# Three units of weights quantised in the attention by GpSimd alone instead of ScalarE and GpSimd together

## The chip, the cores and the metric

The kernel runs on one core of a Trainium2 chip. The metric is the device time of one execution in microseconds (us). The engines of the core are TensorE (PE), VectorE (DVE), ScalarE (ACT), GpSimd (POOL) and SyncE (SP, which issues the DMAs here). They run at the same time and are ordered only by semaphores.

## The reference

Input x is 2 x 512 tokens of width 512. Four layers follow, each as x = x + layer(layernorm(x)):

1. attention with 32 query heads and 8 key/value heads of width 16, with rotary embedding and a full softmax over 512 keys;
2. a feed-forward layer, silu(x W1) * (x W2), then W3, with hidden width 1376. The weights W1, W2 and W3 are quantised and dequantised first: every 64 weights in a row are divided by their largest magnitude, each quotient is replaced by the nearest of 16 code values, and the result is multiplied by that magnitude again:

```python
absmax = jnp.max(jnp.abs(flat), axis=1, keepdims=True)
normalized = flat / jnp.where(absmax == 0, 1.0, absmax)
bounds = (NF4_CODE[:-1] + NF4_CODE[1:]) * 0.5
idx = jnp.searchsorted(bounds, normalized)
return (NF4_CODE[idx] * absmax).reshape(shape)
```

3. a selective state-space scan over 1024 channels with 16 states each;
4. a base matmul plus a routed low-rank part, two of 16 experts per token.

What matters here is that a code is found with 15 comparisons, one for each bound, and that code 7 is 0.0.

## The kernel before

**Quantising.** A unit of weights is a tile of 128x1024 f32: either 128 rows of W1 and of W2 together, or two blocks of 128 columns of W3. The code of a weight is built as a sum over the 15 bounds (`EDGES`) of the distance between neighbouring codes (`STEPS`). Three units are quantised early, during the attention (`EARLY`: rows 0 of W1 and W2, and the first two pairs of W3); the others (`LATE`) in the feed-forward stage, by ScalarE and VectorE.

For an early unit and a bound i, called a level step here, ScalarE's `sign(s)` (line 1143) computes Sign(scale * w + bias) into `EMARK`, and `signs` (line 1163) scales it by STEPS[i]/2 into `ETERM` (or, for i = 0, into the accumulator `EACC`, with a constant). `sign(s + 1)` is issued ahead of the scaling of s. GpSimd's `sums` (line 997) adds the term to the accumulator; the last of a unit's 14 additions writes the codes over the weights. There are 45 level steps in all. The semaphores are `e_term` (a term is written) and `e_add` (an addition is done); `ETERM` and `EMARK` have two buffers each. VectorE uses the results after the attention: `scale_codes` waits for e_add 14 and `w3_finish_early` (line 732) for e_add 42.

**The attention's order.** The attention has 16 groups (2 batches x 8 key/value heads). The loops of all engines run over n from -3 to 16 and t from 0 to 3, so a pair (n, t) is a slot. In a slot of group n

- TensorE issues, four at a time, the score rows of group n+2 (line 1417, needed for the row maxima), the score columns of group n (line 1435), the probabilities times values of the slot before (`values`, line 1446), and in t = 0 to 2 the transposes of the stacked queries and keys of group n+3 (line 1408). In t = 1 it also transposes the maxima of group n+1 (`turn_max`, line 1425), in t = 3 it transposes an output;
- VectorE takes the row maxima of group n+2 (line 639), evacuates the transposes (line 646) and, in t = 0 behind the first maximum, finishes group n-2 (lines 658, 660 and 664, the last an addition of two SBUF tiles into X);
- ScalarE computes two exponentials of 128x1024 (line 1126), and between them the level steps of the slot and, in t = 1, the copy of the maxima (line 1187); in t = 0 it evacuates an output (line 1196);
- GpSimd does one of four parts of `stack(n+4)` (lines 1011 to 1028: split queries and keys in bf16 parts), then the level steps of the slot, and at the end of a group `split_max(n+2)` (lines 1035 and 1037), which waits for all maxima of group n+2;
- SyncE, after the copy of the maxima, issues eight small DMAs (line 432) that put them under the queries of group n+1.

`early(slot)` tells how many level steps are issued before a slot: the slots are numbered 4 * (n + 3) + t, and 45 steps are laid evenly over the first 72. Every engine works strictly in the order in which its instructions are written. A score row may be written only when the maximum of the one two before it has been read, and a pair of score columns only when the exponentials of the slot before have read their banks. Behind the last slot GpSimd does `rstd(1)` for the next layernorm and then what is left of the sums, and ScalarE goes on with the signs of the late units (line 1175).

Of the kernel before, what the change touches and what calls it, by code (L numbers as in the profile page):

```python
# [17 lines left out]
ALU = mybir.AluOpType  # L18
ACT = mybir.ActivationFunctionType
# [5 lines left out]
TS_ = S // P  # L25
EC = E // P
BANK = 512
# [5 lines left out]
NG = NB * KV  # L33
# [6 lines left out]
EDGES_N = 15  # L40


W12, W3 = range(2)
PAIRS = [tuple(range(p, min(p + 2, NH))) for p in range(0, NH, 2)]
EARLY = [(W12, 0), (W3, 0), (W3, 1)]
LATE = [(W12, h) for h in range(1, NH)] + [(W3, k) for k in range(2, len(PAIRS))]
EARLY_STEPS = EDGES_N * len(EARLY)
# [84 lines left out]
EDGES = (NF4[:-1] + NF4[1:]) * np.float32(0.5)  # L132
STEPS = NF4[1:] - NF4[:-1]


def sign_args():

    out = []
    for e in EDGES:
        up = np.nextafter(e, np.float32(np.inf))  # L140
        for s in (1.5, 1.25, 1.125, 1.75, 1.0625, 1.875, 1.375, 1.625):
            c = np.float32(-float(e) * s)
            for c in (c, np.nextafter(c, np.float32(-1e9)), np.nextafter(c, np.float32(1e9))):
                if float(e) * s < -float(c) < float(up) * s:
                    break
            else:
                continue
            break
        else:
            raise AssertionError("no scale separates the edge")  # L150
        out.append((s, float(c)))
    return out


SIGNS = sign_args()
# [40 lines left out]
def build(nc, x, cst, wqkv, bqkv, w1, w2, w3, w_in, conv, wx, lnw, wdt, acol, w_out, base_w, base_b, lora_a, lora_b, out):  # L196
    ctx = ExitStack()
    with ctx:
# [4 lines left out]
        def at(off, n, rows=P):  # L203
            return arena[0:rows, off:off + n]
# [4 lines left out]
        def bank(b, n=1, rows=P):  # L209
            return psum[0:rows, b * BANK:(b + n) * BANK]  # L210
# [6 lines left out]
        const = lambda name, rows=P: C[0:rows, CONSTS[name][0]:CONSTS[name][0] + CONSTS[name][1]]  # L217
# [8 lines left out]
        R0 = small + 144 + 1024  # L226
# [36 lines left out]
        AM3 = at(39460, 4 * 86).rearrange("p (q n) -> p q n", q=4)  # L263
        AMX = at(39804, 172).rearrange("p (g b) -> p g b", g=4)
        EACC = [at(39976, 2 * BANK), at(R0 + 11008, 2 * BANK)]
        EMARK = at(R0, 4 * BANK).rearrange("p (k n) -> p k n", k=2)
        W3F = at(41000, 4 * HF)
        W3R = at(41000, 4 * HF).rearrange("p (j r h) -> p j r h", j=2, r=2)
        W3G = at(41000, 4 * HF).rearrange("p (g h) -> p g h", g=4)
# [3 lines left out]
        ETERM = at(o, 4 * BANK).rearrange("p (k n) -> p k n", k=2); o += 4 * BANK  # L273
# [66 lines left out]
        am_done, w3_v, e_term, e_add, w3_dq, w3_tr, w3_ev, mark_done = (  # L340
            sem(n) for n in ("am_done", "w3_v", "e_term", "e_add", "w3_dq", "w3_tr", "w3_ev", "mark_done"))
        edge_done = [sem("edge_done_a"), sem("edge_done_b")]
        nf_v, dq_done, dq_tr, dq_ev, gu_ps, silu_done, ht_done, y_ps, x_ffn = (
            sem(n) for n in ("nf_v", "dq_done", "dq_tr", "dq_ev", "gu_ps", "silu_done", "ht_done", "y_ps", "x_ffn"))
# [35 lines left out]
        V, A, G_, T = nc.vector, nc.scalar, nc.gpsimd, nc.tensor  # L380
        ht_rows = lambda h: min(P, HF - h * P)
        SLOT = lambda n, t: TS_ * (n + 3) + t
        early = lambda slot: min(max(0, slot) * EARLY_STEPS // SLOT(NG - 1, 0), EARLY_STEPS)
        adds_after = lambda s: (EDGES_N - 1) * (s // EDGES_N) + s % EDGES_N

        def codes(unit):

            m, k = unit
            if m == W12:
                return WR[0:ht_rows(k), k % RING]  # L390
            lo = PAIRS[k][0] * P
            return W3G[:, :, lo:lo + sum(ht_rows(p) for p in PAIRS[k])]

        def like(buf, unit):

            m, k = unit
            if m == W12:
                return buf[0:ht_rows(k)].rearrange("p (w e) -> p w e", w=2)
            n = sum(ht_rows(p) for p in PAIRS[k])
            return buf[:, 0:4 * n].rearrange("p (g h) -> p g h", g=4)  # L400
# [6 lines left out]
        STEP_SUM = float(np.float32(float(NF4[0]) + float(STEPS.astype(np.float64).sum()) / 2))  # L407
# [566 lines left out]
        def _(pool):  # L974
            own = Steps(pool, pool_step)

            def rstd(k):
                for half in range(2):
                    pool.wait_ge(ln_var, 2 * k + half + 1)
                    G_.tensor_tensor(RSTD[:, TS_ * half:TS_ * half + TS_], VARE[:, TS_ * half:TS_ * half + TS_],  # L980
                                     const("mhalf"), ALU.pow).then_inc(ln_rstd, 1)

            pool.wait_ge(ld_const, 16)
            rstd(0)

            def sums(lo, hi):

                for s in range(lo, hi):
                    u, i = divmod(s, EDGES_N)
                    if i:  # L990
                        k = adds_after(s)
                        pool.wait_ge(e_term, s + 1)
                        if k > 1:
                            pool.wait_ge(e_add, k - 1)
                        acc = like(EACC[u % 2], EARLY[u])
                        dst = codes(EARLY[u]) if i == EDGES_N - 1 else acc
                        G_.tensor_tensor(dst, acc, like(ETERM[:, s % 2], EARLY[u]), ALU.add).then_inc(e_add, 1)  # L997

            def stack(g, part):

# [49 lines left out]
            s0 = early(SLOT(NG, TS_))  # L1050
            rstd(1)
            sums(s0, EARLY_STEPS)
            rstd(2)

# [37 lines left out]
            for q in range(NQ):  # L1092
                k, p = q // PER, q % PER
# [8 lines left out]
        def _(act):  # L1102
            own = Steps(act, act_step)
# [23 lines left out]
                             bank(2 + 2 * q, 2).rearrange("p (j t) -> p j t", j=2), ACT.Exp, scale=HD ** -0.5)\  # L1127
                 .then_inc(exp_done, 1)

            made = {}  # L1130

            def sign(s):

                u, i = divmod(s, EDGES_N)
                unit = EARLY[u]
                if s == 0:
                    act.wait_ge(nf_v, 2)
                if i == 0 and unit[0] == W3:
                    act.wait_ge(w3_v, 2)
                if s >= 2:  # L1140
                    act.wait_ge(e_term, s - 1)
                src = codes(unit)
                made[s] = own.step(A.activation(like(EMARK[:, s % 2], unit), src, ACT.Sign, scale=float(SIGNS[i][0]),
                                                bias=const("edge_bias", src.shape[0])[:, i:i + 1]))

            def signs(lo, hi):

                for s in range(lo, hi):
                    u, i = divmod(s, EDGES_N)
                    if s == 0:  # L1150
                        sign(0)
                    if s + 1 < EARLY_STEPS:
                        sign(s + 1)
                    own.wait(made[s])
                    if i == 0:
                        dst = EACC[u % 2]
                        if u >= 2:
                            act.wait_ge(e_add, (EDGES_N - 1) * (u - 1))
                    else:
                        dst = ETERM[:, s % 2]  # L1160
                        if s >= 3:
                            act.wait_ge(e_add, adds_after(s - 2))
                    A.activation(like(dst, EARLY[u]), like(EMARK[:, s % 2], EARLY[u]), ACT.Copy,  # L1163
                                 scale=float(STEPS[i]) / 2, bias=0.0 if i else STEP_SUM).then_inc(e_term, 1)

            def mark(t):

                u, i = ORDER[t]
                unit = LATE[u]
                if i == 0 and unit[0] == W12:  # L1170
                    act.wait_ge(nf_v, unit[1] + 2)
                if t >= NMARK:
                    act.wait_ge(edge_done[ORDER[t - NMARK][0] % 2], 2 * (TURN[t - NMARK] + 1))
                src = codes(unit)
                A.activation(like(MARK[:, t % NMARK], unit), src, ACT.Sign, scale=float(SIGNS[i][0]),  # L1175
                             bias=const("edge_bias", src.shape[0])[:, i:i + 1]).then_inc(mark_done, 1)

            for n in range(-3, NG + 1):
                for t in range(TS_):
                    if 0 <= n < NG:  # L1180
                        exps(TS_ * n + t, 0)
                    signs(early(SLOT(n, t)), early(SLOT(n, t) + 1))
                    if t == 1 and 0 <= n + 1 < NG:
                        act.wait_ge(mt_tr, n + 2)
                        if n + 1 >= 2:
                            act.wait_ge(ld_rows, ROWS_LD * n)
                        A.activation(MTS[0:2 * REP, (n + 1) % 2, :], bank(7)[0:2 * REP].bitcast(BF16)[:, 0:S], ACT.Copy)\
                         .then_inc(mt_ev, 1)
                    if 0 <= n < NG:
                        exps(TS_ * n + t, 1)  # L1190
                    if t == 0:
                        if n >= 1:
                            act.wait_ge(pv_done, TS_ * n)
                            if n >= 3:
                                act.wait_ge(et_tr, n - 2)
                            A.activation(OS[:, (n - 1) % 2, :], bank(6), ACT.Copy).then_inc(os_ev, 1)

            signs(early(SLOT(NG, TS_)), EARLY_STEPS)
            for t in range(2):
                mark(t)  # L1200
            evac_ln(1)
# [129 lines left out]
            for q in range(1, NQ):  # L1331
                k, p = q // PER, q % PER
# [432 lines left out]
```

## Time and profile before

| | before |
|---|---|
| median of 3 runs | 1342.33 us (1336.53 to 1342.41) |
| profiled execution, its own time | 1339.05 us |
| span from first to last instruction | 1337.3 us |
| mean granted clock of TensorE | 0.943 |
| busy, share of the span: PE, DVE, ACT, POOL | 86%, 83%, 60%, 44% |

The span is what the trace covers; the execution's own time is 1.75 us longer. The attention lies between about 70 and 356 us of the span, the feed-forward layer from there to about 670 us, and scan and routed layer behind it. A busy share is a mean over stages with different limits: GpSimd, for one, is idle through the whole feed-forward layer and nearly full in the scan. So the stage itself has to be read, in windows and in the order of time.

### The profile page before, as it was taken

What the parts mean: (1) busy time and instruction counts of PE and PEld (TensorE: products, weight loads), DVE (VectorE), ACT (ScalarE), POOL (GpSimd) and SP (SyncE); (2) the same over time, 40 slices, a digit from 0 to 9 for tenths busy, and PEclk for the clock granted to TensorE, in tenths of its full rate; (3) what the DMA queues carried; (4) which work ended last, traced back from release to release, by engine and by line L of the source; (5) the groups of instructions that cost most, each with busy time, mean ns of one, the idle gap of its engine ahead of it and who ended that gap; (6) DMA issues with size and microseconds to landing.
All of it is one profiled execution on the core that took longest, in us unless ns stands there. A gap on an engine that the chain in (4) does not pass through costs nothing. (4 is left out here: it accounts for less than half of the span.)

```text
span 1337.3 us, 12176 instructions
## 1 busy us (share of the span) xinstructions
PE 1154.6 (86%) x3736; PEld 497.9 (37%) x3736; DVE 1115.0 (83%) x1284; ACT 796.6 (60%) x991; POOL 582.7 (44%) x454
## 2 busy tenths in 40 slices
PE   6869888888668798898889988889988989998998
PEld 3423333332233343343334332333333333346443
DVE  6877888887699999999867798999999999994311
ACT  1047888888698878898512567566655665551100
POOL 0265566664200000000000188998999997980000
PEclk9958999999888999998899999999999999997999
DMA  7000000000001000011000600100161020110000
GB/s 274 1 1 1 2 2 2 1 2 2 16 0 32 26 22 13 0 56 22 1 18 0 254 8 9 41 9 16 52 216 40 16 102 8 39 45 1 9 24 32
DMA packets 30993, 47.26 MB, mean 35 GB/s; under 512 B 8369, under 2 KB 16817, under 8 KB 30673
## 3 DMA queue, kind: packets, MB, share of 16 engines
q1 hardware_dynamic: 30928, 46.47, 10.2%
q8 instruction: 32, 0.52, 0.2%
q14 instruction: 33, 0.26, 0.1%
HBM read 44.10 MB, written 2.23 MB: 35 GB/s over the span
## 5 line engine op out<-in xcount | busy, mean ns | idle before, releaser
L1087 POOL TENSOR_TENSOR arena<-arena 128x1024 f32<-128x1024 f32 x128 | 300.2, 2359 | 44.2 <-DVE arena L864 43.2
L864 DVE TENSOR_TENSOR_SCAN arena<-psum,arena 128x1024 f32<-128x1024 f32 x128 | 290.2, 2278 | 2.4 <-POOL arena L1074 2.4
L1621 PE MATMUL psum<-arena 128*128 128x512 f32 x512 | 253.6, 610 | 16.5 <-POOL arena L1087 15.9
L1309 ACT ACTIVATE psum<-arena 128x512 f32<-128x512 f32 (+1 forms) x256 | 166.3, 682 | 155.1 <-DVE arena L864 154.2
L1175 ACT ACTIVATE arena<-arena 128x1024 f32<-128x1024 f32 (+2 forms) x210 | 224.0, 1107 | 50.3 <-DVE arena L708 37.5
L708 DVE SCALAR_TENSOR_TENSOR arena<-arena 128x1024 f32<-128x1024 f32 (+2 forms) x182 | 207.2, 1190 | 0.0
L639 DVE TENSOR_REDUCE arena<-psum 128x1 f32<-128x512 f32 x256 | 169.8, 685 | 41.5 <-PE psum L1417 39.1
L1531 PE MATMUL psum<-arena 128*128 128x512 f32 (+1 forms) x352 | 166.4, 634 | 15.9 <-ACT arena L1210 15.9
L980 POOL TENSOR_TENSOR arena<-arena 128x4 f32<-128x4 f32 x8 | 8.7, 1086 | 377.3 <-DVE arena L532 377.3
L1621 PEld LDWEIGHTS psum<-arena 128*128 128x128 f32 x512 | 95.6, 194 | 158.5 <-issue 107.2
L1126 ACT ACTIVATE arena<-psum 128x1024 f32<-128x1024 f32 x128 | 126.1, 1022 | 39.1 <-PE psum L1435 39.0
L997 POOL TENSOR_TENSOR arena<-arena 128x1024 f32<-128x1024 f32 x42 | 98.9, 2354 | 106.8 <-ACT arena L1163 106.5
L850 DVE TENSOR_TENSOR arena<-psum,arena 128x1024 f32<-128x1024 f32 x96 | 116.3, 1212 | 3.9 <-PE psum L1594 2.7
L1417 PE MATMUL psum<-arena 96*128 96x512 bf16 x256 | 104.1, 414 | 14.2 <-DVE arena L639 13.6
L1531 PEld LDWEIGHTS psum<-arena 128*128 128x128 f32 (+1 forms) x352 | 70.2, 202 | 108.9 <-issue 88.6
L1516 PE MATMUL psum<-arena 128*128 128x512 f32 (+1 forms) x176 | 83.8, 629 | 11.7 <-issue 8.9
L1435 PE MATMUL psum<-arena 98*128 98x512 bf16 x256 | 77.9, 387 | 15.8 <-ACT arena L1126 13.7
L1074 POOL TENSOR_TENSOR arena<-arena 128x1024 f32<-128x1024 f32 x32 | 75.4, 2356 | 0.1
L1446 PE MATMUL psum<-arena 128*32 128x512 f32 x512 | 69.0, 610 | 0.1
L1634 PE MATMUL psum<-arena 128*128 128x512 f32 x128 | 65.5, 593 | 2.0 <-DVE arena L833 2.0
L970 DVE TENSOR_TENSOR arena<-arena,psum 128x512 f32<-128x512 f32 x8 | 5.5, 688 | 74.0 <-PE psum L1723 74.0
L1108 ACT ACTIVATE arena<-psum 128x512 f32<-128x512 f32 x32 | 18.7, 597 | 77.7 <-PE psum L1373 77.2
(151 smaller groups left out, 1549.6 us busy)
## 6 DMA issues: line engine op xcount, KB each, us to landing
arena<-rows SPq DMA_DIRECT2D x32, 512.0 KB, 7.5
arena<-w SPq DMA_DIRECT2D x20, 256.0 KB, 3.0
arena<-w_in SPq DMA_DIRECT2D x16, 256.0 KB, 2.8
arena<-w_out SPq DMA_DIRECT2D x4, 1024.0 KB, 5.6
arena<-w SPq DMA_DIRECT2D x1, 2752.0 KB, 18.3
arena<-x SPq DMA_DIRECT2D x2, 1024.0 KB, 9.0
arena<-arena SPq DMA_DIRECT2D x128, 1.0 KB, 1.7
arena<-w_in SPq DMA_DIRECT2D x1, 2048.0 KB, 8.4
```

The lines of the kernel that those rows point to most:

```text
L639: V.tensor_reduce(MX[:, g % 2, t, j:j + 1], bank(n % 2), AXX, ALU.max, negate=True).then_inc(max_read, 1)
L708: V.scalar_tensor_tensor(acc, mark, step, acc, ALU.mult, ALU.add).then_inc(done, 2)
L850: V.tensor_tensor(DB[:, r % 2], bank(0).unsqueeze(1).broadcast_to([P, 2, S]), BR[:, 2 * p:2 * p + 2, :], ALU.mult)\
L864: V.tensor_tensor_scan(HF_[:, q % HN, :], bank(2 + 2 * (q % 2), 2), db.rearrange("p n t -> p (n t)"), 0.0, ALU.mult, ALU.add).then_inc(sca ...
L997: G_.tensor_tensor(dst, acc, like(ETERM[:, s % 2], EARLY[u]), ALU.add).then_inc(e_add, 1)
L1087: G_.tensor_tensor(G[q % GN], HF_[:, q % HN, :], CR[:, 2 * p:2 * p + 2, :].rearrange("p n t -> p (n t)"), ALU.mult)\
L1126: A.activation(PR[:, step % 3, 2 * q:2 * q + 2, :], bank(2 + 2 * q, 2).rearrange("p (j t) -> p j t", j=2), ACT.Exp, scale=HD ** -0.5)\
L1175: A.activation(like(MARK[:, t % NMARK], unit), src, ACT.Sign, scale=float(SIGNS[i][0]), bias=const("edge_bias", src.shape[0])[:, i:i + 1]) ...
L1309: A.activation(psum[:, at_ + h:at_ + S], D[k % 2][:, h:S], ACT.Exp, scale=AC[:, NS * (k % DC) + n:NS * (k % DC) + n + 1]).then_inc(da_done, 1)
L1417: T.matmul(bank(n % 2), QT[0:KROWS, g % 4, j, t * P:t * P + P], QT[0:KROWS, g % 4, REP, :], start=True, stop=True).then_inc(max_ps, 1)
L1531: mm = T.matmul(bank(2 + 2 * w + b)[0:n], DQT[:, h % 2, w, c, 0:n], XNT[:, c, b * S:b * S + S], start=(c == 0), stop=(c == EC - 1))
L1621: mm = T.matmul(bank(YS), ident, G[q % GN][:, h * S:h * S + S], start=False, stop=(p == PER - 1 and h == 1))
```

## The change

ScalarE's `sign` and `signs` are removed with their calls and the buffer `EMARK`. GpSimd's `sums` makes the terms itself. For each bound it issues one tensor_scalar that compares the weights with the bound and multiplies the 0 or 1 by the distance: for i < 7 "less or equal" with -STEPS[i], for i >= 7 "greater" with STEPS[i], so that the sum starts from code 7, 0.0, and no constant is added. The bound is `EDGES[i]` as it stands. The addition of level i-1 (`add_level`) is issued behind the comparison of level i. The 42 additions, their shapes and the assignment of steps to slots stay. The waits for `nf_v` and `w3_v` (weights are divided) move from ScalarE to GpSimd.

```diff
+            def add_level(u, i):
+                acc, k = like(EACC[u % 2], EARLY[u]), (EDGES_N - 1) * u + i
+                if i > 1:
+                    pool.wait_ge(e_add, k - 1)
+                dst = codes(EARLY[u]) if i == EDGES_N - 1 else acc
+                pool.wait_ge(e_term, EDGES_N * u + i + 1)
+                G_.tensor_tensor(dst, acc, like(ETERM[:, i % 2], EARLY[u]), ALU.add).then_inc(e_add, 1)
+
             def sums(lo, hi):
                 for s in range(lo, hi):
                     u, i = divmod(s, EDGES_N)
-                    if i:
-                        k = adds_after(s)
-                        pool.wait_ge(e_term, s + 1)
-                        if k > 1:
-                            pool.wait_ge(e_add, k - 1)
-                        acc = like(EACC[u % 2], EARLY[u])
-                        dst = codes(EARLY[u]) if i == EDGES_N - 1 else acc
-                        G_.tensor_tensor(dst, acc, like(ETERM[:, s % 2], EARLY[u]), ALU.add).then_inc(e_add, 1)
+                    if s == 0:
+                        pool.wait_ge(nf_v, 2)
+                    if i == 0 and EARLY[u][0] == W3:
+                        pool.wait_ge(w3_v, 2)
+                    if u and i < 3:
+                        pool.wait_ge(e_add, (EDGES_N - 1) * u)
+                    elif i >= 3:
+                        pool.wait_ge(e_add, (EDGES_N - 1) * u + i - 2)
+                    op, step = (ALU.is_le, -float(STEPS[i])) if i < 7 else (ALU.is_gt, float(STEPS[i]))
+                    dst = like(ETERM[:, i % 2] if i else EACC[u % 2], EARLY[u])
+                    G_.tensor_scalar(dst, codes(EARLY[u]), float(EDGES[i]), step, op, ALU.mult).then_inc(e_term, 1)
+                    if i >= 2:
+                        add_level(u, i - 1)
+                    if i == EDGES_N - 1:
+                        add_level(u, i)
...
             for n in range(-3, NG + 1):
                 for t in range(TS_):
                     if 0 <= n < NG:
                         exps(TS_ * n + t, 0)
-                    signs(early(SLOT(n, t)), early(SLOT(n, t) + 1))
...
-            signs(early(SLOT(NG, TS_)), EARLY_STEPS)
             for t in range(2):
                 mark(t)
             evac_ln(1)
```

## Rows read from the trace of the kernel before

**Rows 1.** Windows: length, busy PE, PEld, DVE, ACT, POOL (instructions), clock, DMA.

```profile
110.00:330.00 220.00, 190.61 (x1240) 70.43 (x1238) 184.38 (x297) 185.55 (x206) 136.14 (x201) 1.00 0.01 2
...
380.00:600.00 220.00, 186.18 (x470) 85.09 (x469) 218.33 (x238) 188.84 (x198) 0.00 (x0) 0.93 0.06 19
```

**Rows 2.** Timeline of PE, line 1446: start, length, instruction.

```profile
191.01 1.07 PE L1446 MATMUL psum<-arena 128*32 128x512 f32 x8
...
194.98 1.07 PE L1446 MATMUL psum<-arena 128*32 128x512 f32 x8
...
198.20 1.06 PE L1446 MATMUL psum<-arena 128*32 128x512 f32 x8
...
202.14 1.06 PE L1446 MATMUL psum<-arena 128*32 128x512 f32 x8
...
207.10 1.06 PE L1446 MATMUL psum<-arena 128*32 128x512 f32 x8
...
210.38 1.06 PE L1446 MATMUL psum<-arena 128*32 128x512 f32 x8
...
214.48 1.07 PE L1446 MATMUL psum<-arena 128*32 128x512 f32 x8
...
218.29 1.07 PE L1446 MATMUL psum<-arena 128*32 128x512 f32 x8
```

**Rows 3.** Instruction groups of ACT: count, busy us, mean ns, idle before, releaser.

```profile
L1126 ACT ACTIVATE arena<-psum 128x1024 f32<-128x1024 f32 x128 | 126.1, 1022 | 39.1 <-PE psum L1435 39.0
...
L1143 ACT ACTIVATE arena<-arena 128x1024 f32<-128x1024 f32 x45 | 51.4, 1144 | 0.2
L1163 ACT ACTIVATE arena<-arena 128x1024 f32<-128x1024 f32 x45 | 47.2, 1049 | 3.0 <-POOL arena L997 3.0
```

**Rows 4.** Timeline of DVE, slot t=0 of group 6, and past the attention.

```profile
201.69 1.37 DVE L664 TENSOR_TENSOR arena<-arena 128x256 f32<-128x256 f32 x1
202.99 2.63 DVE L639 TENSOR_REDUCE arena<-psum 128x1 f32<-128x512 f32 x4
205.53 0.68 DVE L646 COPY arena<-psum 96x1024 bf16<-96x1024 bf16 x1
...
355.84 0.42 DVE L664 TENSOR_TENSOR arena<-arena 128x256 f32<-128x256 f32 x1
```

**Rows 5.** Instruction groups of POOL, whole span.

```profile
L997 POOL TENSOR_TENSOR arena<-arena 128x1024 f32<-128x1024 f32 x42 | 98.9, 2354 | 106.8 <-ACT arena L1163 106.5
...
L1021 POOL COPY arena<-arena 128x256 bf16<-128x256 bf16 x48 | 17.3, 400 | 0.0
...
L1024 POOL COPY arena<-arena 128x64 bf16<-128x64 bf16 x48 | 9.4, 237 | 0.0
...
L1011 POOL CAST arena<-arena 128x320 bf16<-128x320 f32 x16 | 7.2, 452 | 25.0 <-DVE arena L574 24.9
```

**Rows 6.** Timeline of POOL in group 5: split_max and the stack's parts.

```profile
186.65 0.39 POOL L1035 CAST arena<-arena 128x16 bf16<-128x16 f32 x1
...
189.19 0.79 POOL L1018 TENSOR_TENSOR arena<-arena 128x320 bf16<-128x320 f32 x1
...
194.70 1.08 POOL L1021 COPY arena<-arena 128x256 bf16<-128x256 bf16 x3
...
196.84 0.24 POOL L1028 COPY arena<-arena 128x64 bf16<-128x64 bf16 x1
```

**Rows 7.** Timeline: one group's eight DMAs, the attention's end; then landing time.

```profile
207.49 5.19 SPq L432 DMA_DIRECT2D arena<-arena  x8
...
330.27 1.06 PE L1446 MATMUL psum<-arena 128*32 128x512 f32 x8
...
344.30 1.07 PE L1446 MATMUL psum<-arena 128*32 128x512 f32 x8
...
367.60 2.49 DVE L732 TENSOR_TENSOR arena<-arena 128x512 f32<-128x512 f32 x4
...
arena<-arena SPq DMA_DIRECT2D x128, 1.0 KB, 1.7
```

More of the change, by code:

```diff
@@ L265, in build @@
         EACC = [at(39976, 2 * BANK), at(R0 + 11008, 2 * BANK)]
-        EMARK = at(R0, 4 * BANK).rearrange("p (k n) -> p k n", k=2)
         W3F = at(41000, 4 * HF)
@@ L383, in build @@
         early = lambda slot: min(max(0, slot) * EARLY_STEPS // SLOT(NG - 1, 0), EARLY_STEPS)
-        adds_after = lambda s: (EDGES_N - 1) * (s // EDGES_N) + s % EDGES_N
         def codes(unit):
@@ L1128, in exps @@
                  .then_inc(exp_done, 1)
[L1130 to L1164, printed above, removed]
             def mark(t):
```

## The prediction, as put on record

> **What bounds the kernel now.** I read the windows view first, to see which engine is full where the change acts. In the attention's steady part, 110 to 330 us, no engine is full: TensorE 190.6 of 220 us, ScalarE 185.6, VectorE 184.4, GpSimd 136.1, granted clock 1.00, while from 380 us on VectorE is busy 218.3 of 220 [rows 1]. So the stage behind the attention starts when the attention ends and then runs at VectorE's pace. A shorter attention moves everything behind it by the same amount; a faster ScalarE behind it would be worth nothing.
>
> Averages don't say what ends a step. The timeline of TensorE does: in each slot (a group n of heads has four, t = 0 to 3) it issues `values` once, on line 1446, so the distance of two such rows is one slot. By the schedule, 45 level steps lie over 72 slots (the step falls where 0.625 x slot passes a whole number): even groups have one in t = 0, 2 and 3, odd groups in t = 1 and 3. The distances [rows 2], a slot's own running from its `values` to the next:
> - group 5 (odd): t=1 3.97 with a level step, t=2 3.22 without, t=3 3.94 with
> - group 6 (even): t=0 4.96 with, t=1 3.28 without, t=2 4.10 with, t=3 3.81 with
>
> The pattern repeats from group 1 to 12 within 0.1 us, so t=1 and t=2 cost 3.97 to 4.10 with a step and 3.22 to 3.28 without. ScalarE explains it: a step is one Sign (1144 ns) and one Copy (1049 ns), 45 of each, and with two exponentials of 1022 ns that is 4.24 us, less about 0.1 us for every instruction that starts before the last one has ended [rows 3]. Slot t=0 is long for another reason: VectorE has the end of a group there. Its L664 took 1.37 us beside a GpSimd addition, against 0.42 us alone, then four maxima in 2.63 us and an evacuation of 0.68 us [rows 4]. In steady groups without a step in t=0 that slot was just as long, so ScalarE isn't what ends it.
>
> **What is removed.** 45 x (1.144 + 1.049) = 98.7 us of ScalarE's work. Most of it isn't on the path; what it is worth is read from the slots:
> - t=1 has a step in 7 groups (1, 3 to 13): (4.01 - 3.29) x 7 = 5.0 us
> - t=2 in 7 groups (0, 2 to 12): (4.09 - 3.22) x 7 = 6.1 us
> - t=3 in all 14, so no free one is to be seen. VectorE needs about 2.6 + 0.35 us there, TensorE about 3.2 (its slots t=1, t=2 at 3.22 to 3.28 hold the same matmuls). I take 3.2 against 3.87: 0.67 x 13 = 8.7, and 0.3 for group 13
> - t=0: nothing. L664 may get shorter or longer, see below
>
> Sum 20.1 us; a group goes from 16.1 to 4.95 + 3.28 + 3.22 + 3.2 = 14.65 us. Below that it can't go far: 16 maxima at 0.66 us, evacuations of 0.68, 0.68 and about 0.35, and L664 with what stands ahead of it, 1.4 to 2, are 13.5 to 14 us of VectorE [rows 4].
>
> The tail: group 14 has no maxima any more, and its four slots took 344.30 - 330.27 = 14.0 us [rows 7], with exponentials and signs back to back on ScalarE. Without signs the next limit is the transfer of the maxima for group 15: `turn_max` in the second slot, about 2.1 us into the group if a slot is 2 us, its copy about 0.6, eight DMA issues 5.2, landing 1.7 [rows 7], and 0.9 to the next `values`: 10.5 us. That saves 3.5 us.
>
> **What is added, on GpSimd.** 45 tensor_scalar instructions of 128x1024 f32; the 42 additions stay (2354 ns each [rows 5]). Before, GpSimd stood 106.8 us idle ahead of its additions, waiting for ScalarE's Copy [rows 5]; that idle time is the cover. Whether it suffices hangs on X, the time of one tensor_scalar, which no row shows. GpSimd can't run ahead: at each group's end it waits in `split_max` for VectorE's last maximum, and `split_max` and the next `stack` are queued behind its level steps. So its work of a group has to fit in the group:
> - `split_max` and `stack` parts 0 and 1: 186.65 to 189.98, 3.3 us; parts 2 and 3: 194.70 to 197.08, 2.4 us [rows 6]; together 5.7
> - 2.5 steps a group of (2.36 + X), since a comparison waits for the addition just before it
>
> That is 5.7 + 5.9 + 2.5 X = 11.6 + 2.5 X. It fits in 14.65 us if X is under 1.22 us. Bounds of X: below, one-input instructions of GpSimd, copies of 64 elements in 238 ns and 256 in 400 ns, a cast of 320 in 452 ns [rows 5]: 0.18 us + 0.84 ns an element, 1.04 us for 1024. Above, the two-input addition of the same size, 2.36 us. A tensor_scalar reads one tensor, which is what separates the two kinds of rows, so I take 1.04 to 1.2 us: a group's work is 14.2 to 14.6 us. Even groups have three steps, 5.7 + 3 x 3.4 = 15.9 us, and end 1.3 us late; odd ones (12.5 us) give it back. The lateness costs nothing up to about 3 us: `split_max` could follow the last maximum at once, and `turn_max`, which waits for it, comes a whole slot t=0 later, about 5 us [rows 2].
>
> A rule speaks against this value. The Trainium skill (GPSIMD Engine Reference, § Performance versus the Vector engine) gives about 1.8 cycles an element at 1.2 GHz as the best for a tight loop, and a body of three or more operations as bound by its slots. By it X would be an estimated 1.54 us and the sum that of the first rival below; no row here shows a one-input arithmetic instruction on this engine, and the copies' 0.84 ns is better than it.
>
> **The edges.** Before group 0, GpSimd waits for ScalarE's first Copy (part of the 106.8 us); the first comparisons fall in that gap, and the next `stack` has to wait for TensorE's transposes of the one two before. No loss. After the last `split_max` 3 comparisons and 4 additions remain, 12.5 us; VectorE asks for them only in its L732 at 367.60, some 38 us after the last maximum [rows 7]. Covered, with X = 2.36 too. L664 shares something with GpSimd's instructions [rows 4]; the engine was adding there already, so I put the change at 0, within -0.5 to +1.0 us a group. The next that is late is VectorE, in t=0.
>
> **Sum.** 20.1 + 3.5 = 23.6 us. Against the profiled execution (1339.05 us, span 1337.3) that is 1315.5; the median of the runs is 3.3 us above it and gives 1318.7. I forecast 1318.
>
> **Rivals.**
> - GpSimd paces the attention, but mildly: X from 1.25 to 1.75. At 1.54 a group is 11.6 + 3.85 = 15.45 us, so 0.65 x 13 + 3.5 = 12 us saved: 1330. For it: two ALU operations, one a comparison. Against it: the copies' rate.
> - The other sign: a tensor_scalar costs what the addition costs, since both are arithmetic loops on the same cores. With X = 2.36 a group is 17.5 us, 1.4 more than now; 13 x 1.4 - 3.5 = 15 us slower: 1357. It turns at X = 1.9, where 11.6 + 2.5 X passes 16.1 + 0.3. `split_max` then comes late, `turn_max` with it, and TensorE stands there. For it: an addition costs 2.3 ns an element, so this engine is far from its copies' rate once it computes. Against: what they wait for may be their second input.
> - Between: X of 1.75 to 2.05, gain and loss cancel: 1340.
> - Sharing: X is small, but GpSimd, now nearly always busy, holds VectorE's L664 a whole addition longer each group, since that waits for a running one to end. 14 x 1.2 = 17 us go back: 1336. Against: with GpSimd on time L664 meets `stack`'s short instructions, not an addition.
>
> **How the numbers follow.** Forecast 0.42, mild pace 0.21, between 0.10, other sign 0.22, sharing 0.05. Within 0.5% (6.7 us) is about what a measurement can't tell from none. Faster: 0.42 + 0.20 = 0.62; slower: 0.22 + 0.02 = 0.24; same 0.14. The likeliest case alone spans 1311 (L664 shorter, t=3 shorter) to 1325. The range for 8 in 10 reaches from 1311 to 1354, near the other-sign case.
>
> **What would show it.** Right: tensor_scalar under 1.25 us; `values` 3.2 to 3.3 us apart in every t=1, 2 and 3, 14.2 to 14.9 a group; ScalarE waiting for TensorE's scores; TensorE not waiting for GpSimd. GpSimd's busy time grows by 45 X, about 50 us. The stage from 380 us on keeps its length. Wrong: `turn_max` or the stack's transposes waiting for GpSimd's L1035 or L1028 counterparts; groups at 11.6 + 2.5 X; L664 above 2 us; or a t=3 that stays at 3.9, which would mean that something other than ScalarE held it.

## The result: 57 us slower, and the profile after

The changed kernel takes 1399.38 us (median of 4 runs, 1396.86 to 1403.64), the kernel before 1342.37 us on the same chip. The ratio is 1.0438 with a 95% interval of 1.0396 to 1.0481: 4.4% slower, where 1318 us was forecast, and beyond the end of the range (1354 us). The profiled execution has a span of 1400.0 us.

Groups of GpSimd's instructions over the whole span, after (columns: line, engine, operation, shapes, count, busy us, mean ns, idle time before and its releaser; they answer to [rows 5]):

```profile
L1007 POOL TENSOR_SCALAR arena<-arena 128x1024 f32<-128x1024 f32 x45 | 163.5, 3634 | 3.6
L991 POOL TENSOR_TENSOR arena<-arena 128x1024 f32<-128x1024 f32 x42 | 98.7, 2350 | 3.1
```

The new tensor_scalar takes 3634 ns, 1.5 times the addition that stood as the upper bound, and the additions no longer wait for anyone: 3.1 us of idle time instead of 106.8. GpSimd has become the engine of this stage. The windows view says the same (columns as in [rows 1]; the first window lies in the attention, the second, as long as the one of before, in the feed-forward stage):

```profile
130.00:373.00 243.00, 188.95 (x1103) 70.96 (x1095) 157.78 (x261) 105.56 (x120) 233.71 (x221) 0.85 0.01 1
...
440.00:660.00 220.00, 184.77 (x468) 84.50 (x467) 218.33 (x237) 188.57 (x198) 0.00 (x0) 0.92 0.06 20
```

GpSimd is busy 233.7 of 243 us in the attention. The feed-forward stage has VectorE busy 218.33 of 220 us, to the hundredth what it was: in this stretch VectorE sets the pace as before, and nearly all of the loss lies ahead of it.

Who waits, from 60 to 400 us, after (engine, line, waited for: total us, times, longest):

```profile
PEld psum L1401 <- POOL arena L1051: 52.1, 13, 6.3
PE psum L1401 <- POOL arena L1051: 43.6, 13, 5.4
...
PE psum L1384 <- POOL arena L1042: 12.7, 4, 4.8
```

L1401 is `turn_max` and L1051 the end of `split_max`; L1384 transposes a stack and L1042 ends one. TensorE stands for GpSimd in both places, most of all for the late maxima. The timeline of TensorE shows where in a group, after, group 5's end and group 6 (lines of `values`, L1422, and `turn_max`, L1401; rows of other lines are left out):

```profile
229.93 1.06 PE L1422 MATMUL psum<-arena 128*32 128x512 f32 x8
...
233.23 1.06 PE L1422 MATMUL psum<-arena 128*32 128x512 f32 x8
...
238.97 0.59 PE L1401 MATMUL psum<-arena 128*8 128x128 bf16 x4 [2.21 <-POOL arena L1051]
240.03 1.94 PE L1422 MATMUL psum<-arena 128*32 128x512 f32 x8
```

The slot t=3 ahead of it is 3.30 us (229.93 to 233.23): without ScalarE's step it is as short as forecast. Slot t=0 is 6.8 us instead of 4.96, because `turn_max` waited. From group 1 to 12, slots t=2 and t=3 are 3.22 and 3.29 us; t=0 is 4.7 to 16.7 and t=1 3.3 to 5.8 us. After such a wait the `values` matmuls take 1.94 us in place of 1.06 at first, and the granted clock of the window is 0.85 against 1.00 before: TensorE, having stood, runs for a while at the lower of its two levels. That part hides in GpSimd's time, since GpSimd is the one waited for.

GpSimd's own timeline, after, in group 6:

```profile
238.42 0.20 POOL L1049 CAST arena<-arena 128x16 bf16<-128x16 f32 x1
238.70 0.22 POOL L1051 TENSOR_TENSOR arena<-arena 128x16 bf16<-128x16 f32 x1
...
240.27 3.63 POOL L1007 TENSOR_SCALAR arena<-arena 128x1024 f32<-128x1024 f32 x1
243.98 2.35 POOL L991 TENSOR_TENSOR arena<-arena 128x1024 f32<-128x1024 f32 x1
```

A level step is 3.71 + 2.30 = 6.0 us, and 2.5 of them with the 5.7 us of stack and `split_max` make 20.7 us a group. The `values` of slot t=0 start at 153.7 us in group 2 and at 356.0 in group 12: 20.2 us a group. The 0.5 us between the two is a small over-count: these ten groups hold 25 comparisons but only 23 additions, since a unit of 15 comparisons needs 14 additions.

Where the 57 us come from, by the first `values` of a stage: the attention's first is at 117.9 us instead of 110.99 (+6.9, `turn_max` waited 4.6 and 3.2 us in the groups ahead of it); that of slot t=0 of group 14, where no maxima are left, at 392.0 instead of 330.27 [rows 7] (+54.8 more); the last at 410.9 instead of 352.3 (3.1 given back, as the tail needs no signs). Sum +58.6 us by the end of the attention. The two profiled executions differ by 62.7 us as a whole (1401.79 against 1339.05), the medians by 57.0. The other 4.1 us arose behind the attention, where the change does nothing. What made them isn't shown; executions of one kernel differ by as much, and the profiled one of before was itself 3.3 us under the median.

### The profile page after: what moved, and what is told of

Read it like the earlier page. It is cut to its first block and busy times, and to the rows that moved or that the text cites. A ratio compares the mean times of both kernels' runs of the same rounds, so it can differ in the third digit from the quotient of the medians.

```text
span 1400.0 us, 12088 instructions
## 1 busy us (share of the span) xinstructions
PE 1181.3 (84%) x3736; PEld 508.6 (36%) x3736; DVE 1110.8 (79%) x1284; ACT 710.1 (51%) x901; POOL 745.4 (53%) x499
## 5 line engine op out<-in xcount | busy, mean ns | idle before, releaser
L1007 POOL TENSOR_SCALAR arena<-arena 128x1024 f32<-128x1024 f32 x45 | 163.5, 3634 | 3.6
L1393 PE MATMUL psum<-arena 96*128 96x512 bf16 x256 | 113.2, 450 | 15.1 <-DVE arena L637 14.5
L1411 PE MATMUL psum<-arena 98*128 98x512 bf16 x256 | 83.8, 414 | 2.0 <-ACT arena L1140 1.1
L1422 PE MATMUL psum<-arena 128*32 128x512 f32 x512 | 76.9, 676 | 0.1
L1393 PEld LDWEIGHTS psum<-arena 96*128 96x128 bf16 x256 | 26.2, 104 | 112.5 <-issue 97.7
```

The costliest lines, as they stand in the source:

```text
L1007: G_.tensor_scalar(dst, codes(EARLY[u]), float(EDGES[i]), step, op, ALU.mult).then_inc(e_term, 1)
L1393: T.matmul(bank(n % 2), QT[0:KROWS, g % 4, j, t * P:t * P + P], QT[0:KROWS, g % 4, REP, :], start=True, stop=True).then_inc(max_ps, 1)
```

## Experiments

What is to be told apart: is the length of one instruction the whole error, so that the rest of the sum (slots, groups, tail, cover) stands; or is there something else in GpSimd's being busy (sharing with VectorE, the late `split_max`, the new order of waits). And why is the instruction so long.

### Which instruction is dear

Each level i of a unit gets its own form. (The edit is shortened here: each form stands on one line with its line number in that kernel, and the semaphore increment is left out. Levels 4 to 6 and 9 to 14 are under the dots.)

```diff
-                    G_.tensor_scalar(dst, codes(EARLY[u]), float(EDGES[i]), step, op, ALU.mult).then_inc(e_term, 1)
+                    if i == 0:  ins = G_.tensor_scalar(dst, src, e, st, ALU.is_gt, ALU.mult)    # L1011
+                    if i == 1:  ins = G_.tensor_scalar(dst, src, e, None, ALU.is_gt)             # L1013
+                    if i == 2:  ins = G_.tensor_scalar(dst, src, st, None, ALU.mult)             # L1015
+                    if i == 3:  ins = G_.tensor_scalar(dst, src, st, e, ALU.mult, ALU.add)       # L1017
...
+                    if i == 7:  ins = G_.tensor_copy(dst, src)                                   # L1025
+                    if i == 8:  ins = G_.tensor_scalar(half(dst), half(src), e, st, ALU.is_gt, ALU.mult)  # L1027
...
```

> The 45 comparisons are replaced by different one-input instructions of GpSimd on 128x1024 f32, three samples of each form (codes are not computed). Only the instruction's own length is asked. Theory A, each of the two ALU operations costs a pass: compare+multiply 3.63 us, one operation alone about 1.9 us (0.18 + half of 3.45), copy 1.04 us. Theory B, the comparison is the dear part: compare alone about 3 us, multiply alone and multiply+add about 1.1 to 1.5 us, max+min the same. Theory C, any tensor_scalar costs 3.63 us whatever it does. By length: 512 columns of compare+multiply 1.9 us if there is no large fixed part, near 3.6 us if it is fixed. Theory D, contention with VectorE holds it: the three samples of one form would differ by more than 0.2 us.

Groups of GpSimd's instructions in that run (one execution; only the lengths are read from it, and from the next one):

```profile
L1033 POOL TENSOR_SCALAR arena<-arena 128x1024 f32<-128x1024 f32 x12 | 43.8, 3649 | 1.0
...
L1011 POOL TENSOR_SCALAR arena<-arena 128x1024 f32<-128x1024 f32 x3 | 10.9, 3640 | 0.0
...
L1015 POOL TENSOR_SCALAR arena<-arena 128x1024 f32<-128x1024 f32 x3 | 8.4, 2815 | 0.3
L1013 POOL TENSOR_SCALAR arena<-arena 128x1024 f32<-128x1024 f32 x3 | 8.4, 2799 | 0.0
...
L1027 POOL TENSOR_SCALAR arena<-arena 128x512 f32<-128x512 f32 x3 | 5.8, 1932 | 0.3
...
L1017 POOL TENSOR_SCALAR arena<-arena 128x1024 f32<-128x1024 f32 x3 | 3.1, 1047 | 0.3
L1025 POOL COPY arena<-arena 128x1024 f32<-128x1024 f32 x3 | 3.1, 1037 | 0.0
```

None of the theories holds as stated. Theory A wanted 1.9 us for one operation alone; it takes 2.8 us. Theory B wanted the comparison to be the dear part; but a multiplication alone takes as long as a comparison alone, 2.8 us, and so do an addition (2785 ns) and a maximum (2771 ns), and max with min (L1033) costs what compare with multiply costs. Theory C wanted one price for all; but the pair multiply, add takes 1047 ns, less than either alone and as little as the copy. Theory D falls because the three samples of each form agree within 0.1 us. The length grows with the columns, 1932 ns for 512: a fixed part of 0.2 us. Other pairs were measured by the same kind of edit:

> As the first run of forms (codes not computed), with other pairs of operations on 128x1024 f32. Known: multiply+add 1.05 us, multiply, add, max or is_gt alone 2.8, is_gt+multiply and max+min 3.65. Theory A, only the pair multiply+add has a fast loop: add+multiply, subtract+multiply, multiply+multiply, add+add all 3.6 us. Theory B, all pairs of add, subtract and multiply are fast: 1.05 us each, and only pairs with a comparison or max are slow. is_gt+add and multiply+is_gt 3.6 us under both. Multiply+add on 512 columns: 0.6 us. The addition of a tile with itself 1.9 us, as the multiplication was, two different inputs 2.36.

Groups of GpSimd's instructions there (L1011 add then multiply; L1013 subtract, multiply; L1015 multiply, multiply; L1017 add, add; L1019 is_gt, add; L1021 multiply, is_gt; L1023 multiply, subtract; L1031 an addition of two different tiles, L1027 of a tile with itself):

```profile
L1017 POOL TENSOR_SCALAR arena<-arena 128x1024 f32<-128x1024 f32 x3 | 11.0, 3653 | 0.3
L1021 POOL TENSOR_SCALAR arena<-arena 128x1024 f32<-128x1024 f32 x3 | 10.9, 3644 | 0.3
L1013 POOL TENSOR_SCALAR arena<-arena 128x1024 f32<-128x1024 f32 x3 | 10.9, 3636 | 0.2
L1023 POOL TENSOR_SCALAR arena<-arena 128x1024 f32<-128x1024 f32 x3 | 10.9, 3633 | 0.3
L1019 POOL TENSOR_SCALAR arena<-arena 128x1024 f32<-128x1024 f32 x3 | 10.9, 3632 | 0.3
...
L1031 POOL TENSOR_TENSOR arena<-arena 128x1024 f32<-128x1024 f32 x3 | 7.0, 2343 | 0.0
L1027 POOL TENSOR_TENSOR arena<-arena 128x1024 f32<-128x1024 f32 x3 | 5.7, 1892 | 0.1
L1015 POOL TENSOR_SCALAR arena<-arena 128x1024 f32<-128x1024 f32 x3 | 3.2, 1083 | 0.3
L1011 POOL TENSOR_SCALAR arena<-arena 128x1024 f32<-128x1024 f32 x3 | 3.1, 1040 | 0.0
```

Three pairs are fast: multiply-add, add-multiply and multiply-multiply, at 1.04 to 1.08 us. Every other pair tried takes 3.63 to 3.65 us whatever the operations are, add-add and subtract-multiply too, so neither theory A nor B fits fully. Where the fast ones come from isn't settled by this; the numbers look like a general loop with a price per operation beside a few special ones, and that reading is only argued: why a single multiplication takes 2.8 us stays open. Contention isn't it: the 45 comparisons of the changed kernel lie within 3628 and 3723 ns, in stretches where VectorE is busy and where it waits.

### Is the length the whole error

```diff
-                    G_.tensor_scalar(dst, codes(EARLY[u]), float(EDGES[i]), step, op, ALU.mult).then_inc(e_term, 1)
+                    G_.tensor_copy(dst, codes(EARLY[u])).then_inc(e_term, 1)
```

> Each comparison is replaced by a plain f32 copy of the same 128x1024 tile (codes are not computed), the order, the waits and the 42 additions stay. So X is what the prediction assumed, about 1.04 us. If X was the only wrong term of the sum: groups 14.2 to 14.9 us, time 1314 to 1323 us, 20 to 27 us faster than before. If GpSimd's nearly constant use of SBUF holds VectorE's last addition of a group (the sharing rival): 1333 to 1340 us, L662 above 2 us in most groups. If GpSimd's work in the attention is harmful whatever X is: above 1342 us.

Measured: 1319.17 us (1313.69 to 1322.43), ratio 0.9819 (0.9783 to 0.9855) to 1342.31 us before. The prediction's own sum for X = 1.04 us gave 1318.7. The copy's row in that run:

```profile
L1007 POOL COPY arena<-arena 128x1024 f32<-128x1024 f32 x45 | 47.8, 1062 | 0.3
```

The groups are 4.7 to 5.1 + 3.29 + 3.22 + 3.29 = 14.5 to 14.9 us, but for groups 3 and 9, whose t=0 took 7.28 and 6.34 us (see the split version below). That the sum is met within 0.5 us is partly luck: these two groups lost 3.7 us, which the sum didn't have, and the attention's first `values` came 2.0 us earlier than before, which it didn't have either.

```diff
+                    part = lambda a: a[:, :, 0:a.shape[2] // (1 if i < 3 else 2)]
-                    G_.tensor_scalar(dst, codes(EARLY[u]), float(EDGES[i]), step, op, ALU.mult).then_inc(e_term, 1)
+                    G_.tensor_scalar(part(dst), part(codes(EARLY[u])), float(EDGES[i]), step, op, ALU.mult).then_inc(e_term, 1)
```

> The comparisons of levels 3 to 14 cover 512 of the 1024 columns (codes are wrong there), the first three of each unit stay whole. X is 1.9 us for 36 of 45 if the time grows with the columns. By group = 11.6 + 2.5 X that is 16.3 us, close to the 16.1 us before: 1338 to 1348 us, no clear change, which is the turning point of the other-sign rival. If the loss comes from something else than GpSimd's length (a wait in the new order, for one), it stays above 1370 us.

Measured: 1346.62 us (1341.28 to 1351.57), ratio 1.0030 (1.0012 to 1.0047). The instruction groups, and `values` in slot t=0 of groups 2 and 12:

```profile
L1008 POOL TENSOR_SCALAR arena<-arena 128x512 f32<-128x512 f32 x36 | 69.9, 1941 | 3.1
L1008 POOL TENSOR_SCALAR arena<-arena 128x1024 f32<-128x1024 f32 x9 | 32.7, 3632 | 0.5
...
140.04 1.06 PE L1423 MATMUL psum<-arena 128*32 128x512 f32 x8
...
312.68 1.06 PE L1423 MATMUL psum<-arena 128*32 128x512 f32 x8
```

The expectation worked with 1.9 us and left out the nine whole comparisons. With them the mean X is 2.28 us, for which 11.6 + 2.5 X gives 17.3 us a group; the ten groups between the two rows took 17.26 us each. The time is 4.3 us above before, while the prediction's sum would give 1.2 x 13 - 3.5 = 12 us for that X. So the turning point lies a little below a mean of 2.28 us. That fits the stated 1.9 roughly and doesn't place it: from this run with the sum's slope of 32.5 us per us of X it is an estimated 2.15 us.

Mean lengths of 1.06, 2.28 and 3.63 us thus give 1319, 1347 and 1399 us, with the same order and the same waits. The length alone makes the sign.

### Throughput or a late split_max

In the changed kernel TensorE waits for `split_max`. That could mean that a long step stands in a bad place in GpSimd's queue.

```diff
                 for t in range(TS_):
...
-                    sums(early(SLOT(n, t)), early(SLOT(n, t) + 1))
+                    if t < TS_ - 1:
+                        sums(early(SLOT(n, t)), early(SLOT(n, t) + 1))
                 if 0 <= n + 2 < NG:
                     split_max(n + 2)
+                sums(early(SLOT(n, TS_ - 1)), early(SLOT(n, TS_ - 1) + 1))
```

> The change, only that the level step of slot t=3 is issued behind split_max instead of ahead of it; GpSimd's work of a group is the same. If GpSimd's work per group sets the pace (11.6 + 2.5 X = 20.7 us), nothing is gained but once, at the start: 1390 to 1402 us. If it is the late split_max, that is the place of the 6 us of the last step in the queue, a group gets up to 6 us shorter: 1330 to 1350 us.

Measured: 1402.12 us (1401.78 to 1402.57), ratio 1.0460 (1.0423 to 1.0496): the upper edge of the first branch, and far from the second. Waits from 105 to 390 us in that run:

```profile
PEld psum L1386 <- POOL arena L1042: 56.4, 12, 8.9
PE psum L1386 <- POOL arena L1042: 52.3, 11, 8.6
```

TensorE now waits for the stack (L1386, its transposes) instead of for the maxima: 52.3 us, where the changed kernel had 39.0 us of `turn_max` in the same stretch. The wait moved and the time stayed, so it's GpSimd's work per group, not the place of one instruction. A reader of the chain alone would have blamed `split_max`.

### What the attention costs without the quantising

The sums of the early units are left out altogether, with VectorE's two waits for them:

```diff
-            dve.wait_ge(e_add, EDGES_N - 1)
...
-            dve.wait_ge(e_add, (EDGES_N - 1) * len(EARLY))
...
             def sums(lo, hi):
...
-                for s in range(lo, hi):
...
+                pass
```

> Neither comparisons nor additions of the three early units, on any engine (their codes are left out; VectorE's two waits for them too). It shows what the attention costs without the quantising at all. If VectorE and TensorE end a group: t=1 to 3 stay at 3.2 to 3.3 us as with GpSimd alone, t=0 falls from 4.95 to about 4.0 us, since L664's counterpart no longer waits for an addition; groups 13.8 us, time 1303 to 1311 us. If t=0 isn't set by that addition: groups 14.7 us, 1316 to 1320 us.

Measured: 1317.86 us (1317.55 to 1319.67), ratio 0.9818 (0.9796 to 0.9840): the second branch. Groups are 4.97 + 3.29 + 3.22 + 3.29 = 14.77 us. Timeline of that kernel in slot t=0 of group 6 (VectorE, GpSimd and TensorE; rows of other lines left out):

```profile
193.24 0.80 POOL L1000 TENSOR_TENSOR arena<-arena 128x320 f32<-128x320 f32 x1
...
193.59 0.73 DVE L662 TENSOR_TENSOR arena<-arena 128x256 f32<-128x256 f32 x1
...
194.24 2.66 DVE L637 TENSOR_REDUCE arena<-psum 128x1 f32<-128x512 f32 x4
...
195.06 0.38 PE L1366 MATMUL psum<-arena 96*128 96x512 bf16 x1 [0.62 <-DVE arena L637]
```

VectorE's addition is down to 0.73 us (it meets the stack's subtraction, which ends at 194.04), yet the slot is as long. The addition starts 0.21 us behind the slot's `values`, at 193.38; before it started 0.45 us ahead of them [rows 2, 4]. From its end to the next `values` it is 4.04 us before and 4.06 us here, so the end of this addition does set the slot; it was 0.64 us shorter and came 0.66 us later. That VectorE had a lead before because ScalarE stretched the slots t=1 to 3 is our reading, and no run isolates it.

So 4.97 us isn't the shortest that slot can be. In group 12 of the same run no stack is left to meet, and the slot is 4.66 us (286.74 - 282.08):

```profile
282.08 1.06 PE L1395 MATMUL psum<-arena 128*32 128x512 f32 x8
...
282.29 0.43 DVE L662 TENSOR_TENSOR arena<-arena 128x256 f32<-128x256 f32 x1
...
286.74 1.06 PE L1395 MATMUL psum<-arena 128*32 128x512 f32 x8
```

The time of 1318 us is what the kernel takes without the quantising; 0.3 us in each of the groups 2 to 11 is VectorE still waiting for GpSimd's stack.

### A version that beats both

ScalarE's slot had room for one of its two instructions: two exponentials and a Sign are 3.0 us. The fast form of GpSimd can do the other, the scaling. ScalarE computes the Signs of a slot again, where it did before, into three buffers (that part of the edit, and the waits, are left out here):

```diff
-                    G_.tensor_scalar(dst, codes(EARLY[u]), float(EDGES[i]), step, op, ALU.mult).then_inc(e_term, 1)
+                    pool.wait_ge(e_mark, s + 1)
+                    G_.tensor_scalar(dst, like(EMARK[:, s % 3], EARLY[u]), float(STEPS[i]) / 2, 0.0 if i else STEP_SUM,
+                                     ALU.mult, ALU.add).then_inc(e_term, 1)
```

> ScalarE makes the Signs of the 45 level steps again (1144 ns each, three buffers), and GpSimd scales them by one tensor_scalar multiply+add (1047 ns in the run of forms) in the place where the change has its comparison (3634 ns); ScalarE's Copies are gone. The whole reference is computed. By the length theory: GpSimd's group is 5.7 + 2.5 x (2.36 + 1.05) = 14.2 us, as in the run with copies (1319.2 us), and ScalarE's slot is 2 x 0.95 + 1.05 = 3.0 us, under the 3.2 us of the others: 1317 to 1323 us, about 22 us faster than before. If a level step on ScalarE costs a slot whatever its length (its place between the exponentials): half or more of the 28 paid slots stay long, 1328 to 1335 us.

Measured: 1322.09 us (1319.63 to 1325.29), ratio 0.9864 (0.9836 to 0.9892). It's the first branch; a level step costs a slot only by its length. Two slots stood out, in group 3 (7.86 us) and group 9 (7.52 us), where units end and a step holds two additions. GpSimd, VectorE and TensorE in group 3:

```profile
148.39 2.36 POOL L993 TENSOR_TENSOR arena<-arena 128x1024 f32<-128x1024 f32 x1
148.41 2.62 DVE L664 TENSOR_TENSOR arena<-arena 128x256 f32<-128x256 f32 x1
...
151.78 0.59 PE L1408 MATMUL psum<-arena 96*128 96x512 bf16 x1 [2.51 <-DVE arena L639]
```

The VectorE addition began 0.02 us behind GpSimd's and ended 0.28 us behind its end; alone it takes 0.42 us [rows 4]. TensorE stood 2.51 us for the maxima behind it. That is the sharing rival, real but in two groups. The last addition of a unit then went behind the next unit's first scaling (shown against the split version, without its waits):

```diff
+                    if u and i == 0:
+                        add_level(u - 1, EDGES_N - 1)
                     if i >= 2:
                         add_level(u, i - 1)
-                    if i == EDGES_N - 1:
+                    if s == EARLY_STEPS - 1:
                         add_level(u, i)
```

> The split version (ScalarE's Signs, GpSimd's multiply+add and additions; whole reference), with the last addition of a unit moved behind the first scaling of the next unit, so that no level step holds two additions. In the split version groups 3 and 9, which hold the ends of units 0 and 1, have a slot t=0 of 7.9 and 7.5 us instead of 4.97, with VectorE's L664 held 2.6 us by GpSimd's additions. If the pair of additions is the cause, both fall to 5 us or a little above and the time is 4 to 6 us shorter than the split version: 1316 to 1319 us. If it is only GpSimd's load by group (three steps in even groups), they stay where they are and the time is 1320 to 1323 us.

Measured: 1318.31 us (1316.27 to 1319.96), ratio 0.9825 (0.9807 to 0.9842), 23.7 us faster than before and 81 us faster than the change. Against the split version it is 3.8 us by the medians, and the two intervals touch; the slots carry this step. `values` on TensorE at group 3, split version first, then this one with VectorE's and GpSimd's instructions:

```profile
148.21 1.06 PE L1437 MATMUL psum<-arena 128*32 128x512 f32 x8
156.07 1.06 PE L1437 MATMUL psum<-arena 128*32 128x512 f32 x8
```

```profile
148.16 1.06 PE L1441 MATMUL psum<-arena 128*32 128x512 f32 x8
148.37 0.43 DVE L664 TENSOR_TENSOR arena<-arena 128x256 f32<-128x256 f32 x1
148.37 0.51 POOL L1054 TENSOR_TENSOR arena<-arena 128x16 bf16<-128x16 f32 x1
...
152.82 1.07 PE L1441 MATMUL psum<-arena 128*32 128x512 f32 x8
```

7.86 us became 4.66, and group 9's 7.52 became 4.66. The time stands at the 1317.86 us of the kernel without any of this work. It isn't a floor: in the odd groups from 3 to 11 the slot t=0 is 4.66 to 4.74 us here, since L664 gets through in 0.43 to 0.46 us, and in the even groups from 4 to 10 it is still 4.97 to 4.98, with L664 at 0.73 to 0.74. What is left to win there is about 0.3 us a group, and no run tried it.

## Why the prediction was wrong

- **The price of the new instruction.** This step failed. It was put at 1.04 to 1.2 us, with 1.04 and 2.36 us as ends; it measured 3.63 us. The value came from copies and casts ("reads one tensor, which is what separates the two kinds of rows"), and the upper end from the same-size addition. Reading isn't what the instruction pays for: a multiplication alone, one input, takes 2.8 us, more than the two-input addition. Neither end was a bound, since no row of before held an arithmetic instruction with immediates on this engine. The range's upper end, 1354 us, hung on that end. The turning point was stated at 1.9 us, so what was missing was a case beyond 2.36.
- **The Trainium skill's rule** (GPSIMD Engine Reference, § Performance versus the Vector engine) was weighed as the one against this value. The 1.54 us estimated from its figure is on the right side and still under half of the measured 3.63 us; the measurement decides. The first rival, which took that value, would have forecast a faster kernel too.
- **What is removed.** Right in mechanism and size: t=1 and t=2 at 3.29 and 3.22 us as taken; t=3 at 3.29 where 3.2 was taken; the groups at 14.8 instead of 14.65. The tail's group 14 took 10.6 us in the copy run against 10.5 forecast, and TensorE did wait for the small DMAs there (0.93 us ahead of the last score columns).
- **Slot t=0.** Right that it gains nothing. The reason given, that L664's wait for an addition makes it long, was part of it: with no addition of GpSimd's left the slot is 4.97 us, because L664 then starts later and meets the stack, and 4.66 us where it meets nothing.
- **GpSimd has to fit in the group**, 11.6 + 2.5 X. Right: 20.7 us by it and 20.2 measured, 17.3 and 17.26 in the half-width run. Break-even was put at 1.9 us; the half-width run puts it below 2.28 us, at an estimated 2.15.
- **The edges.** "No loss" ahead of group 0 held in the copy run (first `values` at 109.0 us), not with the long instruction: 6.9 us.
- **Sharing.** Small, as its chance of 0.05 said: 2.9 and 2.6 us in two groups of the split version. In the changed kernel L664's counterpart took 2.50 and 2.48 us in two groups, where GpSimd was late anyway.
- **The other-sign rival** had the mechanism and the place (TensorE waiting in `turn_max`) but a price of 15 us instead of 57, as its X was 2.36. With 3.63 its sum gives 4.58 x 13 - 3.5 = 56 us. That this is so near is partly luck: it counts 59.5 us for the groups, where 54.8 were measured, and nothing for the 6.9 us ahead of group 0.

## What to carry to other kernels

When work moves to an engine that has no row of that very operation, the nearest row is not a bound; if the sign hangs on one length, say at which length it turns and leave room beyond the dearest neighbour. On GpSimd, write elementwise steps as multiply-add, add-multiply or multiply-multiply with two immediates, even where one operation would do (shown for f32 tiles of 128x1024 with two constants). Divide work between two engines by slots: find what each slot has left (here 1.3 us of a 3.2 us slot on ScalarE, and about 3 us a group on GpSimd beside its additions) and hand over only the part that fits.

## What was not expected of the hardware

- On GpSimd a tensor_scalar of 128x1024 f32 takes 2.77 to 2.82 us with one operation (multiply, add, max, is_gt), 3.63 to 3.65 us with two of most pairs, and 1.04 to 1.08 us with multiply-add, add-multiply and multiply-multiply, as long as a copy (1.04 us). A second operation can make it 2.7 times faster.
- An addition or multiplication of a tile with itself takes 1.89 us, of two different tiles 2.35 us.
- VectorE's addition of two SBUF tiles and GpSimd's instructions hold each other up. Begun 0.02 us behind a GpSimd addition, L664 took 2.62 us instead of 0.42. GpSimd can be the one held too, and then loses little, as VectorE's instruction is short: beside L664 at 148.37 (above) its addition of 128x16 took 0.51 us instead of 0.22, and one of the twelve max-min instructions of the first run of forms, begun together with VectorE's addition, took 3.91 us instead of 3.62. Its 45 comparisons in the changed kernel took 3.63 to 3.72 us.
- TensorE that had waited for GpSimd came back slow: eight `values` matmuls in 1.94 us instead of 1.06, at a mean granted clock of 0.85 in the window against 1.00 before.
